# Mix products spread over single slots of a state recurrence, with normalizations on ScalarE, gates copied out of PSUM and the scan output kept on chip

## The diff under test

The mix is scheduled by slots (256 in a chunk) instead of half-steps: a product's matmuls are issued one `k` (or two) to a slot, in odd slots too, and TensorE waits ahead of each product, through `bank_read`, only for what frees the bank of the product ahead of it. ScalarE copies `z`, the gate and the swiglu gate out of PSUM first (`copy_z`, `copy_gate`, `copy_swi`) and takes the tanh from SBUF; VectorE's silu products then read SBUF. The scaling steps of the three layernorms and of the RMS norms go from VectorE (`tensor_scalar`) to ScalarE (`normed`, `to_unit`, `unit_qk`), with a small VectorE operation (`spread`) for the shift. The scale `s3` is multiplied into `w3` once, by GpSimd at the start, through HBM, so `add_mlp` has one VectorE operation for two. The running sums of the second mixer have a start column in each of 8 runs, which ScalarE fills and saves (`seed`, `keep_sums`). The output `y` of the recurrence stays in SBUF (`yt`) instead of going to HBM and back, with the rows of a tile reordered to suit. The rows of `V` and `B` come with one DMA for each sequence instead of three, and the fill of `slots` is 128 DMAs instead of 16, of the same bytes in sum. The order in which weights are fetched and the half-steps at which they are fetched follow the new slots.

```diff
-Z_AT = (0, 1, 2, 3)
-XN_AT = (5, 6)
-QK_AT = (7, 8, 9, 10)
-GT_AT = (11, 12, 13, 14)
-O_AT = (15, 17)
-KT_AT = (19, 20)
-QT_AT = (21, 22)
-V_AT = (23, 24)
-XT_AT = (25, 26)
-UP_AT = tuple(range(28, 44, 2))
-SWI_AT = (44, 45, 46, 47)
-OUT_AT = (48, 49)
-H1_AT = tuple(range(50, 82, 4))
-H2_AT = tuple(range(82, 114, 4))
-W3_AT = (114, 118)
...
+Z_AT = (1, 3, 5, 7)
+XN_AT = (9, 12)
+QK_AT = (14, 15, 17, 19)
+GT_AT = (21, 22, 23, 25)
+O_AT = ((27, 28), (30, 31))
+KT_AT = (32, 34)
+QT_AT = (35, 36)
+XT_AT = (40, 43)
+V_AT = (39, 42)
+GATE_AT = (44, 48, 52, 56, 60, 64, 68, 72)
+UP_AT = (46, 50, 54, 58, 62, 66, 70, 74)
+H1_AT = ((75, 76, 77, 78, 79, 80, 81, 82), (85, 86, 87, 88, 89, 90, 91, 92), (94, 95, 96, 97, 98, 99, 100, 101),
+    (102, 103, 104, 105, 106, 107, 108, 109), (112, 113, 114, 115, 116, 117, 118, 119), (120, 121, 122, 123, 124,
+    125, 126, 127), (129, 130, 131, 132, 133, 134, 135, 136), (138, 139, 140, 141, 142, 143, 144, 145))
...
+ORDER = sorted(USED_AT, key=lambda p: USED_AT[p])
+OF_ATTENTION = ("xn", "qk", "kT", "qT", "v", "swi", "out")
+FREED_BY = {"z": ("z_free", TT), "xn": ("xn_ok", KD), "qk": ("qk_cp", TT), "gT": ("gT_ok", KI), "o": ("o_add", 2),
+            "kT": ("ew_ok", KD), "qT": ("eq_ok", KD), "v": ("kv_ok", KD), "xt": ("xt_ok", KD), "gate": ("g_free", KH),
+            "up": ("hid_ok", KH), "h1": ("h1_ok", KH), "h2": ("h2_ok", KH), "out": ("at_add", 2), "w3": ("x2_ok", 2)}
...
+SILU_Z_AT = (4, 5, 8, 10)
+SILU_GATE_AT = (47, 51, 55, 59, 63, 67, 71, 75)
...
+NORM_0_AT = {17: (0,), 18: (1, 2, 3)}
+NORM_2_AT = {106: (0,), 108: (1, 2, 3)}
...
-                    for i in range(PARTS):
-                        sp.dma_start(vrow[q + PARTS * i:q + PARTS * (i + 1), buf, hf], d["V_STEPS"][s, :, j]
-                                     ).then_inc(in_v[buf][hf], 16)
-                        sp.dma_start(brow[q + PARTS * i:q + PARTS * (i + 1), buf, hf],
-                                     d["B_STEPS"][s, i, j].partition_broadcast(PARTS)).then_inc(in_b[buf][hf], 16)
+                    sp.dma_start(vrow[q:q + PAIRS, buf, hf], d["V_STEPS"][s, :, j].partition_broadcast(PARTS)).then_inc(in_v[buf][hf], 16)
+                    sp.dma_start(brow[q:q + PAIRS, buf, hf], d["B_STEPS"][s, :, j].unsqueeze(1).broadcast_to([PARTS, PARTS, STEPS * STATE])).then_inc(in_b[buf][hf], 16)
...
-            def chunk_y(m):
-                for r in range(2):
-                    sp.wait_ge(y_out[r], (m + 1) * (YBLKS // 2 * BATCH * 16))
-                    hold(sp, sp_passed)
-                sp.wait_ge(S("h2_ps"), FIRST + m * KH)
-                hold(sp, sp_passed)
-                for l in range(2):
-                    sp.dma_start(yt[l * CHUNK:(l + 1) * CHUNK], d["Y_CHUNK"][l, m]).then_inc(S("y_in"), 16)
...
-                    if k % (HALF_STEPS // 2) == 30:
-                        sp.dma_start(d["SLOTS_FILL"][c * 2 + k // (HALF_STEPS // 2)], d["x_rows"]).then_inc(filled, 16)
+                    if k % (HALVES * STEPS) == 0:
+                        sp.dma_start(d["SLOTS_FILL"][c * ROW_BLOCKS + k // (HALVES * STEPS)], d["x_rows"]
+                                     ).then_inc(filled, 16)
...
+            def bank_read(m, product, i, attn):
+
+                at = ORDER.index((product, i)) - 1
+                while not attn and ORDER[at][0] in OF_ATTENTION:
+                    at -= 1
+                before, j = ORDER[at]
+                name, per, place_in = freed_by(before, j)
+                pass_ = m - 1 if before in OF_ATTENTION else m
+                if at < 0:
+                    pass_ = pass_ - 1
+                pe.wait_ge(S(name), pass_ * per + (FIRST + place_in + 1))
...
-                if not tail and j:
-                    pe.wait_ge(S("hid_ok"), FIRST + m * KH + j)
...
+                if n in GATE_AT:
+                    bank_read(m, "gate", GATE_AT.index(n), attn)
+                    gate(m, GATE_AT.index(n), False)
+                if n in UP_AT:
+                    bank_read(m, "up", UP_AT.index(n), attn)
+                    up(m, UP_AT.index(n), False)
...
+                for j in range(KH):
+                    if n == H1_AT[j][0]:
+                        bank_read(m, "h1", j, attn)
+                    if n in H1_AT[j]:
+                        hidden_1(m, j, (H1_AT[j].index(n),), False)
+                    if n == H2_AT[j][0]:
+                        bank_read(m, "h2", j, attn)
+                    if n in H2_AT[j]:
+                        hidden_2(m, j, (H2_AT[j].index(n),), False)
...
-                        if n % 2 == 0 and m is not None:
-                            mix(m, k, not (isinstance(m, int) and m == 0))
-                    if not (last and k + 3 >= HALF_STEPS):
-                        pe.wait_ge(dve_kept, c * HALF_STEPS + k + 2)
-                        hold(pe, pe_passed)
-                        e_rows(c + (k + 3) // HALF_STEPS, (k + 3) % HALF_STEPS)
+                        if m is not None:
+                            mix(m, n, not (isinstance(m, int) and m == 0))
+                        if n % 2 == 0 and not (last and k + 3 >= HALF_STEPS):
+                            pe.wait_ge(dve_kept, c * HALF_STEPS + k + 2)
+                            hold(pe, pe_passed)
+                            e_rows(c + (k + 3) // HALF_STEPS, (k + 3) % HALF_STEPS)
...
-                if not (isinstance(c, int) and c == 0 and b < 2):
-                    act.wait_ge(y_out[b % 2], (c * (YBLKS // 2) + b // 2) * (BATCH * 16))
-                act.activation(y[:, b % 2], bank[:, Y0], ACT.Copy).then_inc(y_cp, 1)
-
-            def y_store(c, b):
-                act.wait_ge(y_cp, c * YBLKS + b + 2)
-                for s in range(BATCH):
-                    at = s % LANES * 32 + s // LANES * YBLK
-                    act.dma_start(d["Y_BLK"][s, c * YBLKS + b], y[at:at + YBLK, b % 2]).then_inc(y_out[b % 2], 16)
-
...
+            def normed(m, n, i, src, dst):
+
+                act.wait_ge(S("sh_ok", n), FIRST + m + 1)
+                act.activation(dst[:, i], src[:, i], ACT.Identity, scale=rstd[:, n, i:i + 1],
+                               bias=shift[:, n, i:i + 1]).then_inc(S("lnx", n), 1)
...
-            def tanh_gate(m, j, tail):
+            def copy_gate(m, j, tail):
                 act.wait_ge(S("gate_ps"), FIRST + m * KH + j + 1)
-                act.activation(mb[:, j], bank[:, j % 2 * 2 if tail else M0], ACT.Tanh, scale=half_s1[:, j:j + 1]
-                               ).then_inc(S("g_th"), 1)
+                act.activation(mb[:, j], bank[:, j % 2 * 2 if tail else M0], ACT.Identity, scale=k_["s1"][:, j:j + 1]
+                               ).then_inc(S("g_free"), 1)
+
+            def tanh_gate(m, j):
+                act.wait_ge(S("g_free"), FIRST + m * KH + j + 1)
+                act.activation(ma[:, j], mb[:, j], ACT.Tanh, scale=0.5).then_inc(S("g_th"), 1)
...
+            def to_unit(m, i):
+                if i == 0:
+                    act.wait_ge(S("xrs_ok"), FIRST + m + 1)
+                    act.wait_ge(S("out_ok"), FIRST + m)
+                act.activation(xn2[:, i], x2[:, i], ACT.Identity, scale=sm[:, 12 + i:13 + i]
+                               ).then_inc(S("xr_ok"), 1)
...
+            def unit_qk(m, c, i):
+                act.wait_ge(S("qk_rs"), FIRST + m + 1)
+                act.activation(qk[:, i, c * DIM:(c + 1) * DIM], qk[:, i, c * DIM:(c + 1) * DIM], ACT.Identity,
+                               scale=sm[:, 24 + 2 * i + c:25 + 2 * i + c]).then_inc(S("qk_n"), 1)
...
+            def seed(m):
+
+                act.wait_ge(S("kept"), FIRST + m * 2)
+                act.wait_ge(S("kT_ps"), FIRST + (m + 1) * KD)
+                for i in range(2):
+                    act.activation(starts(u_runs[:, 4 * i:4 * i + KD]), carry[:, i], ACT.Copy).then_inc(S("seeded"), 1)
+
+            def keep_sums(m, i):
+                act.wait_ge(S("ckv_ok" if i else "cw_ok"), FIRST + (m + 1) * KD)
+                act.wait_ge(S("seeded"), FIRST + (m + 1) * 2)
+                act.activation(carry[:, i], ends(qk_runs[:, KD * i:KD * (i + 1)]), ACT.Copy).then_inc(S("kept"), 1)
...
+            pool.wait_ge(s3_in, 48)
+            for i in range(2):
+                pool.tensor_tensor(w[:, 2 + i].rearrange("p (k d) -> p k d", d=DIM),
+                                   w[:, i].rearrange("p (k d) -> p k d", d=DIM),
+                                   k_["s3"][:].unsqueeze(1).broadcast_to([P, KH // 2, DIM]), ALU.mult
+                                   ).then_inc(folded, 1)
...
+            def spread(m, n):
+
+                dve.wait_ge(S("ln_ok", n), FIRST + m + 1)
+                dve.scalar_tensor_tensor(out=shift[:, n], in0=mv[:, n, :, 0], scalar=-1.0, in1=rstd[:, n], op0=ALU.mult,
+                                         op1=ALU.mult).then_inc(S("sh_ok", n), 1)
...
-            def silu_gate(m, j, tail):
+            def silu_gate(m, j):
                 dve.wait_ge(S("g_th"), FIRST + m * KH + j + 1)
```

(178 more changed lines are left out.)

613 lines of the change are left out of this document (278 added, 335 removed).

## The computation

```python
def step(h, inp):                       # first mixer, 512 steps
    u_t, dt_t, B_t, C_t = inp
    dA = jnp.exp(dt_t[:, :, None] * A_mean)
    dB = dt_t[:, :, None] * B_t[:, None, :]
    h = dA * h + dB * u_t[:, :, None]
    y_t = jnp.einsum('bds,bs->bd', h, C_t)
    return (h, y_t)
...
y = y * lax.rsqrt(jnp.mean(jnp.square(y), axis=-1, keepdims=True) + eps) * norm_w
y = y * _silu(z)
return jnp.einsum('btd,od->bto', y, out_proj_w)

# first feed-forward part: 256 -> 1024 -> 1024 -> 1024 -> 256
h = jax.nn.silu(_tlin(x, w1_w, w1_s)) * _tlin(x, w2_w, w2_s)
h = jax.nn.gelu(_tlin(h, h1_w, h1_s), approximate=False)
h = jax.nn.gelu(_tlin(h, h2_w, h2_s), approximate=False)
return _tlin(h, w3_w, w3_s)

# second mixer
qkv = jnp.einsum('btd,ed->bte', rms_norm(x), w_qkv)
q, k, v = jnp.split(qkv, 3, axis=-1)
q = rms_norm(q)
k = rms_norm(k)
w = jnp.exp(k)
kv = w * v
w = jnp.cumsum(w, axis=1)
kv = jnp.cumsum(kv, axis=1)
y = kv / (w + 1e-06)
y = jax.nn.sigmoid(q) * y
uv = jnp.einsum('bte,fe->btf', y, w_swiglu)
u, g = jnp.split(uv, 2, axis=-1)
return x + jnp.einsum('btd,ed->bte', u * jax.nn.silu(g), w_out)

x = _layernorm(x + L0_attn(x))
x = _layernorm(x + L0_ffn(x))
x = _layernorm(x + L1_attn(x))
x = _layernorm(x + L1_ffn(x))
```

## The kernel as it stood

| | |
|---|---|
| time, median of 3 | 6285.27 us (6284.0 to 6291.06) |
| profiled execution, its own time | 6273.25 us |
| its span in the profile | 6271.6 us |
| TensorE / weight load busy | 4955.4 us (79%) / 1806.3 us (29%) |
| VectorE busy | 3942.4 us (63%) |
| ScalarE busy | 3262.1 us (52%) |
| GpSimd busy | 3952.3 us (63%) |
| granted TensorE clock, mean | 0.821 |
| DMA | 1155.00 MB, 333813 packets, mean 184 GB/s |

### Its profile

One profiled execution on the slowest core, in us unless ns is written; L12 is line 12 of the kernel. 1 busy time (PEld: TensorE's weight loads), 2 busy tenths in 40 slices (PEclk: granted clock), 3 DMA queues, 4 the chain that ended last, 5 costly groups with the idle time before them and its releaser, 6 DMA issues. The chain is left out here.

```text
span 6271.6 us, 90806 instructions
## 1 busy us (share of the span) xinstructions
PE 4955.4 (79%) x20772; PEld 1806.3 (29%) x20772; DVE 3942.4 (63%) x4493; ACT 3262.1 (52%) x3647; POOL 3952.3 (63%) x2254
## 2 busy tenths in 40 slices
PE   5458888987897788778977887788779877389993
PEld 3301112222222222222222222222222233256662
DVE  7758887777777776777767767776777731200003
ACT  4546665765665466646764666466647631011111
POOL 2369998986787678768876887688768800310004
PEclk8755568987997799779977997899779988589996
DMA  2356666764565466646654666466557721223233
GB/s 91 99 201 239 243 230 221 261 234 171 206 242 207 169 213 233 208 173 224 225 205 172 222 234 209 168 221 239 202 175 239 253 59 47 100 91 120 100 120 101
DMA packets 333813, 1155.00 MB, mean 184 GB/s; under 512 B 84448, under 2 KB 138208, under 8 KB 327136
## 3 DMA queue, kind: packets, MB, share of 16 engines
q1 hardware_dynamic: 311168, 1071.57, 48.8%
q0 software_dynamic: 13920, 69.22, 3.4%
q10 hardware_dynamic: 8192, 8.40, 0.4%
HBM read 1084.51 MB, written 77.07 MB: 185 GB/s over the span
## 5 line engine op out<-in xcount | busy, mean ns | idle before, releaser
L1384 POOL TENSOR_TENSOR s_h<-s_decay,s_h 128x768 f32<-128x768 f32 x2048 | 3679.7, 1832 | 1001.5 <-ACT s_decay L1130 678.2
L1420 DVE TENSOR_TENSOR s_h<-s_h,bank 128x1024 f32<-128x1024 f32 x2048 | 2484.6, 1215 | 600.2 <-POOL s_h L1384 402.2
L1130 ACT ACTIVATE s_decay<-s_decay,s_a_neg 128x1536 f32<-128x1536 f32 x1024 | 1606.1, 1568 | 358.4 <-DMA s_decay<-dt_rows 357.3
L729 PE MATMUL bank<-s_vrow,s_brow 9*128 9x512 bf16 x4096 | 925.7, 449 | 732.6 <-DVE s_h L1420 619.1
L755 PE MATMUL bank<-s_h,s_cdiag 128*32 128x512 f32 x8192 | 1345.9, 735 | 17.6 <-ACT s_y L1143 17.6
L1135 ACT ACTIVATE bank<-bank,s_a_neg 128x512 f32<-128x512 f32 x1024 | 673.6, 658 | 1001.1 <-PE bank L743 994.8
L729 PEld LDWEIGHTS bank<-s_vrow,s_brow 9*128 9x128 bf16 x4096 | 216.1, 93 | 2554.5 <-issue 2553.4
L1410 DVE TENSOR_TENSOR s_h<-bank,s_h 128x512 f32<-128x512 f32 x1024 | 698.5, 682 | 35.1 <-ACT bank L1135 34.5
L876 PE MATMUL bank<-m_mb,m_w 128*128 128x512 f32 x1024 | 535.8, 653 | 31.3 <-ACT m_ma L1196 26.8
L862 PE MATMUL bank<-m_ma,m_w 128*128 128x512 f32 x1024 | 528.0, 645 | 9.7 <-ACT m_mb L1191 9.6
L743 PE MATMUL bank<-s_drow,s_unit 3*128 3x512 bf16 x1024 | 456.8, 447 | 69.5 <-DMA s_drow<-dt_parts 48.7
(11 more groups left out here) (194 smaller groups left out, 4161.1 us busy)
## 6 DMA issues: line engine op xcount, KB each, us to landing
s_decay<-dt_rows SPq DMA_DIRECT2D x1024, 768.0 KB, 4.8
m_w<-in_units SPq DMA_DIRECT2D x224, 512.0 KB, 4.0
s_vrow<-v_parts SPq DMA_DIRECT2D x3072, 12.0 KB
s_brow<-b_parts SPq DMA_DIRECT2D x3072, 3.0 KB
v_parts<-p_part SPq DMA_DIRECT2D x24, 512.0 KB, 3.0
slots<-in_x_tiles SPq DMA_DIRECT2D x16, 768.0 KB, 6.8
e_xs<-slots SPq DMA_DIRECT2D x24, 512.0 KB, 9.6
expert_out<-e_made SPq DMA_DIRECT2D x23, 512.0 KB, 9.2
```

The costliest lines, as they stand in the source:

```text
L729: mm = pe.matmul(bank[:, X0 + n % 2 * PAIR + b], brow[q:q + PAIRS, buf, hf, at * STATE:(at + 1) * STATE], vrow[q:q + PAIRS, buf, hf, at * ...
L1130: act.activation(decay[:, k % RING], decay[:, k % RING], ACT.Exp, scale=a_neg[:, 1:2]).then_inc(decay_ok, 1)
L1384: pool.tensor_tensor(h[:, t % 2, g * PAIR:(g + 1) * PAIR, DCOLS:], decay[:, k % RING, g % 2 * PAIR:(g % 2 + 1) * PAIR], h[:, (t + 1) % 2, ...
L1420: dve.tensor_tensor(h[:, t % 2, g * PAIR:(g + 1) * PAIR], h[:, t % 2, g * PAIR:(g + 1) * PAIR], bank[:, X0 + n % 2 * PAIR:X0 + (n % 2 + 1) ...
```

## Measured

| | before | after |
|---|---|---|
| time, median of 4 | 6287.85 us (6284.0 to 6291.06) | 5808.65 us (5793.23 to 5817.51) |
| profiled execution, its own time | 6273.25 us | 5808.26 us |
| its span | 6271.6 us | 5806.4 us |
| granted TensorE clock, mean | 0.821 | 0.862 |
| TensorE / VectorE / ScalarE / GpSimd busy | 79 / 63 / 52 / 63% | 84 / 66 / 59 / 69% |

A forecast was written before the change was run, and what follows sets the result against it. The prediction took the recurrence, at best at GpSimd's pace, as the bound: 1,792 slots beside the mix falling from 4,188 to 3,692 us, fold and tail even, so 6285 - 496 = 5789 us; predicted 5790 us, range 5590 to 6030.

The forecast's parts named there:

- The pace: Recurrence slots beside a mix: 2.06 us each expected against 2.34, so 1,792 slots take 3,692 us, 496 us fewer.
- dense stretches of the mix: Where the mix is dense and even, the recurrence was said to run at GpSimd's pace, 1.82 us; dense stretches span 1.82 to 2.17.
- The waits in line: VectorE's in-order waits, 102.0 us for the gate's tanh and 64.0 us for the up product in 3000 us, delay adds.
- The norms: Norms leave VectorE for ScalarE, which is busy 2859.67 of 4680 us and should fit them; no separate size given.
- The two ends: Fold at the start and tail behind the recurrence, taken as even: no change in time.
- The feared side: ScalarE's added work ahead of the decays' exponentials makes GpSimd wait each slot: 2.37 us a slot, about 6340 us; slower 0.07.

## Review

### Why the prediction was right, and where it missed

**The main cause.** The kernel became 479 us faster (6287.85 to 5808.65 us), and in the profile the gain arose in the seven chunks of the recurrence with a mix beside them (4,197 to 3,694 us). Two causes account for nearly all of it. First, the order of VectorE's work around the gate and up products: with VectorE's product put back to one slot behind TensorE's, and the running sums back among the gates, but the copies out of PSUM kept, the changed kernel took 6081.04 us, 272 us more. VectorE waits in line for those products while the adds that release GpSimd and TensorE stand behind it: GpSimd's waits for the adds fell from 246.5 us in 2600 to 17.8, and were 177.6 with the old order back. With VectorE's product in the very slot of TensorE's, the kernel took 6325.32 us, about what it took before the change. TensorE's granted clock in the gate stretch moved with the waits (0.79 before, 1.00 after, 0.78 with the old order back); no run separates what the clock alone costs. Second, the number of DMAs that SyncE issues: with three DMAs for a sequence's rows again instead of one, the changed kernel took 6002.74 us, 194 us more; going from three to one alone made the kernel before 158 us faster. In the first of these GpSimd's waits for the adds stayed at 10.8 us, while its waits for the decays rose from 306.8 to 454.3 us. 272 and 194 are 466 of the 479 us, though costs taken back one at a time need not add up.

**The pace.** The prediction put 2.06 us to a slot beside the mix, 3,692 us for 1,792 slots. The profiled execution took 3,694 us, where it had taken 4,197. An agreement to 2 us is luck: 2.06 was chosen between 1.82 and 2.17 us, and over 1,792 slots these are 627 us apart. The reading behind it was that dense stretches of the mix already ran near GpSimd's pace, so that the sparse ones could follow. For the gate stretch it held: it went from 3.16 to 1.97 us a slot, and the granted clock there from 0.79 to 1.00. For the dense stretches it held only in part. The 1.82 us was read in the unrolled last chunk and the 2.17 us in the loop. In the kernel before, slots 128 to 224 of a chunk, counted from GpSimd's starts, took 2.15 us each in the loop and 1.91 in the last chunk; with the row DMAs alone changed they took 1.97 and 1.87. So the dense stretches of the loop had a loss of their own, which fewer row DMAs took away.

**The waits in line.** The prediction took VectorE's 166 us of waits for gate and up products in 3000 us as the sign of what was wrong. The runs bear it out: those waits are 22.5 us in 2600 us now; with the old order back they were 201 us (105.6 and 95.8), and the time rose by 272 us. With the running sums alone moved back among the gates the kernel took 5896.25 us, which is 88 of these; the rest, 184 us by subtraction, is the place of VectorE's products. With the old order the copies out of PSUM bring little: that run, at 6081.04 us, is 51 us faster than the kernel before with single row DMAs (6131.79), and this is shared with all else that changed. That the early copy is what lets VectorE's share come later is argued from the code; no run leaves the copies out.

**The step that failed: where the gain comes from.** The prediction let the order of the mix, the early copies and the norms earn all 496 us and did not price the row DMAs at all. They were worth 158 to 194 us. The mechanism stood in the profile before, where ScalarE waited 232.3 us in 3000 us for the decays' DMAs and TensorE 88.4 us for the rows. In the loop, SyncE issued a decay's DMA 3.01 us on average after its buffer was free; with fewer row DMAs alone it was 1.38 us. In the unrolled last chunk it had been 0.82 us: beside its DMAs SyncE executed 1,991 other instructions in a chunk of the loop, most of them register moves and arithmetic, and 190 in the unrolled one. The sum came out right all the same because the pace of 2.06 us was taken from stretches of the trace, whatever it was that slowed the others, and by a lucky choice within their range.

**The norms.** The prediction named it among the gains that the change takes the norms off VectorE. With them back on VectorE the kernel took 5837.96 us, 29 us more: a small term.

**The two ends.** The prediction took the fold of `s3` into `w3` and the tail as even; they cost 5 and 11 us. A further 24 us in the profile behind the last expert's matmul (123 us against 99) do not come from the new schedule: the kernel before with only the row DMAs changed also showed 124 us. In both profiles ScalarE has two waits of 21 to 24 us there whose releaser the trace does not name; their cause is open.

**The feared side.** The way to a slower kernel that the prediction feared was that ScalarE's added work would delay the decays. It did not outweigh the gain: GpSimd waited 306.8 us in 2600 us for the decays, against 430.5 us in as long a stretch before. It was not free either: with the norms off ScalarE again this wait was 265.4 us.

**What was not tried.** The output kept on chip, the smaller fills, the folded scale, the copies out of PSUM and TensorE's own new slots were not run apart. If the two main causes simply add, little of the 479 us is left for them; that they add is not shown.

The Trainium skill says in "PSUM — Partial Sum Buffer", section "Engine vs sequencer instructions", that VectorE's queue is strictly first in, first out; the traces agree, in that with VectorE's product in the slot of TensorE's the adds stood 4 to 5 us behind a waiting product. In "DMA: Bandwidth & Descriptors", section "Issuing engines are not separate DMA queues", it says that the sequencer's time to initiate a DMA "is usually small relative to the DMA itself". Here the issues counted: in the loop of the kernel before, the twelve issues for the rows of two sequences kept SyncE for 4.62 us (median), as long as the 4.8 us from issue to landing of one decay's DMA that waits behind them.

### What to carry to other kernels

Where one in-order engine both closes a recurrence and consumes other products, place its share of those products some slots behind the producer's, and free the producer's buffer early with another engine; here VectorE's share in the producer's own slot cost 517 us, more than the whole change brought. Look at how late each DMA is issued after its buffer is free, by stage: a queue that issues many small transfers ahead of a critical one shows as a wait of the consumer for the critical one (here ScalarE's for the decays). For the size of a gain, the pace of the stretches that already run well gave a near figure here without all causes being known; but ask what sets such a stretch apart, for the fastest one here lay in unrolled code.

### What the runs showed of the hardware that was not expected

VectorE's gate product, 128x512 f32, took 687 ns in the kernel before, with one input in PSUM, and 1,113 ns after, with both inputs in SBUF. In the run where VectorE stood waiting ahead of it, and GpSimd stood too, the same operation with both inputs in SBUF took 693 ns. So the copy out of PSUM made the operation 62% longer on average where GpSimd works beside it. The records of the changed kernel show how. Of its 64 gate products, 48 began about 1.2 us into a GpSimd product of 1.8 us; they took 1,159 to 1,178 ns and ended about 550 ns after the GpSimd product did. One that began 266 ns ahead of that end took 814 ns, and the other 15, which began with no GpSimd product under way, took 680 to 691 ns. The 48 GpSimd products were no longer than the rest (1,825 ns against 1,843). These times fit an operation that is held until GpSimd's product ends. The Trainium skill, "SBUF — State Buffer", section "Who interferes with whom", says that a VectorE operation with two SBUF inputs can contend with GpSimd's reads for a shared pair of ports; these numbers agree with it.

One DMA for three did not take a third of SyncE's time: about 0.75 us to issue in the loop, against 0.25 us for each of the three. With the other instructions between them, the row DMAs of two sequences took SyncE 4.62 us as twelve issues and 3.57 as four in the loop, and 3.76 and 2.98 us in unrolled code. The edit moved a chunk of the loop by 27 to 36 us and an unrolled chunk by -4 to 21 us. Why the last chunk of the kernel before gained 21 us and its other unrolled chunk with a mix under 1 us is open.
